# A four-layer convolution network on eight cores: 8x8 patches, depthwise products on quarters of the array, dense signs doubled on chip

## The chip, the cores and the metric

The kernel runs on the 8 cores of one Trainium2 chip, one image of the batch on each; the cores share nothing but the chip. The time is that of the slowest core, in microseconds of the device, as the median of several executions. TensorE (PE in the profile) multiplies, VectorE (DVE) and ScalarE (ACT) evict its results and make statistics, GpSimd (POOL) and SyncE (SP) issue most transfers.

## The reference

```python
def reference(x, L0.., L1_W, L2.., L3..):          # x: 8 x 32 x 384 x 384, float32
    x = x + depthwise(gn(x), w1, b1, w2, b2)       # layer 0
    x = x + dense(gn(x), W)                        # layer 1
    x = x + depthwise(gn(x), ...)                  # layers 2 and 3
    x = x + depthwise(gn(x), ...)
def gn(v):      # 16 groups of 2 channels: (v - mean) / sqrt(var + 1e-5)
def depthwise(v, w1, b1, w2, b2):
    kernels = relu(v.mean((2, 3)) @ w1 + b1) @ w2 + b2    # one 3x3 kernel for each image and channel
    return conv3x3(v, kernels)                            # pad 1, each channel by itself
def dense(v, W):
    return conv3x3(sign(v), sign(W))                      # 32 channels to 32, pad 1
```

(Written in short; the three depthwise layers have weights of their own.)

## The kernel before

The image (32 channels of 384x384 floats) stays in SBUF as `y`, [128, 32, 1152]: the 128 partitions are the pixels of one 16x8 patch (`S`=16, `R`=8), the free axis runs over the 48x24 patches, cut into three thirds of 384 (`KN`). Normalization is folded into the weights, so a depthwise convolution of one channel is a product of a 128x128 matrix (`w_center`, line 1015) with `y`, plus a product with what lies around the patch: 52 halo rows for each channel, of which a pair of channels takes 64 partitions each, so that their product (`w_halo`, line 1026) uses half of the array's rows. Each pair has 6 center and 6 halo products of 384 columns in fp32, whose results lie in six PSUM banks; ScalarE (`evict`, L578) and VectorE (L841, L844) copy them back into `y`.

Halo rows are shifted copies of `y` (of `x` in the first layer), made by DMA into a ring of three batches (`HALO_SLOTS`) of two pairs: `copy_halo` (L360) is called by SyncE for the sides, 12 DMAs a batch, and by GpSimd for the corners, 8 a batch. GpSimd then overwrites what lies outside the image by the channel's mean (`border`, L501), 8 strips on 24 or 48 columns a batch. In GpSimd's loop, a turn first issues the corners of batch b+3 and then fixes the borders of batch b+2.

VectorE builds the next batch's weights by predicated copies (L712) and products (L723) between its evictions, and in the second depthwise layer also takes the statistics of the pair before (L851). In the first depthwise layer TensorE adds up the sums of each evicted pair (`sign_sums`, L1006) between the centers and the halos of the next pair; ScalarE makes their mean (L585) and, ahead of its own eviction, the pair's sign planes (L600), which go to DRAM.

The dense layer works on six windows of four patch rows. SyncE loads a window's signs from DRAM (`load_signs`, L415) with channels on partitions in four groups of 32 pixel planes each. TensorE adds to each output tile the products with 32 or 64 rows (L1099) and the whole one (L1103), fp8; ScalarE evicts a whole window into `d_stage` (L638), VectorE transposes it in two pieces of 32x32 blocks (L919) and adds them to `y` together with GpSimd (L924, L524); statistics follow on VectorE (L894) and, for six channels, on ScalarE (L610, L618). The window's signs for the next but one come in once its products are done.

At the start `y` is loaded by 15 DMAs of a pair (two channels on 128 partitions, 9 KB each) and three for the last pair; at the end each evicted pair is stored by one DMA of ScalarE, the last pair in three pieces by SyncE (L465). Before each depthwise layer a chain of small steps makes the means, the hidden layer and the first weights (`first_weights`); `turn_over` are filler products of TensorE in that time.

## Time and profile before

| | us |
|---|---|
| median of 3 executions (slowest core) | 578.69 (578.37 to 579.87) |
| span of the profiled execution, core 4 | 577.1 |
| spans of the other cores in it | 572.8 to 576.5 |
| TensorE busy | 452.3 (78%) |
| weight loads of TensorE busy | 227.7 (39%) |
| VectorE busy | 338.0 (59%) |
| ScalarE busy | 231.4 (40%) |
| GpSimd busy | 253.7 (44%) |
| DMA | 73.34 MB in 47100 packets |

The profiled execution is a little shorter than the median of the timed ones. Busy shares are averages over stages that differ: by the span's start in us, loading and statistics of `x` up to 87 (with the first weights), the first depthwise layer to 190, the dense layer with its start and end to 339, the second depthwise layer to 442, the third to 573. DMA-issuing instructions are shown for GpSimd with a duration, but not counted as busy. TensorE has one record for each of the two passes of an fp32 product.

### The profile page before, as it was taken

To read this page: it belongs to the slowest core of one execution; us is meant where nothing else is said; L and a number is where in the kernel's file an instruction comes from. 1 tells how busy PE (TensorE), PEld (TensorE's weight loads), DVE (VectorE), ACT (ScalarE), POOL (GpSimd) and SP (SyncE) were. 2 spreads that over 40 slices of the span, in tenths; PEclk is the share of its full clock that TensorE was granted. 3 is DMA by queue.
4 is the path that set the end of the run, shared out by engine and by line. 5 is a ranking of instruction groups with operands and counts; after the bars stand their busy time and mean duration, and the time that the engine had idled before them with its cause. 6 is when DMAs were issued, how large, how long until landed. Compare 5 with 4: busy or idle time off the path is not lost.

```text
span 577.1 us, 7500 instructions; the slowest of 8 cores (572.8 to 577.1 us)
## 1 busy us (share of the span) xinstructions
PE 452.3 (78%) x2522; PEld 227.7 (39%) x2522; DVE 338.0 (59%) x898; ACT 231.4 (40%) x443; POOL 253.7 (44%) x417
## 2 busy tenths in 40 slices
PE   0000469999999749999994889999998999939866
PEld 0000245555555413333331445555554555425433
DVE  0535469776675201698889979867766844313301
ACT  0658714445554403457558603334332132212212
POOL 9400051666630000776665836757664253345220
PEclk9999989999999869999998899999999999969998
DMA  8999730444427365688800144444444567747644
GB/s 232 314 329 331 253 125 9 118 118 119 120 73 115 57 76 53 53 69 73 72 2 1 22 82 78 81 81 78 85 77 74 143 207 232 240 112 232 207 175 164
DMA packets 47100, 73.34 MB, mean 127 GB/s; under 512 B 34643, under 2 KB 37078, under 8 KB 43222
## 3 DMA queue, kind: packets, MB, share of 16 engines
q1 hardware_dynamic: 37168, 48.64, 42.7%
q10 hardware_dynamic: 2742, 17.99, 8.0%
q0 software_dynamic: 7152, 6.24, 3.6%
q8 instruction: 20, 0.33, 0.3%
q14 instruction: 18, 0.15, 0.1%
HBM read 33.73 MB, written 23.99 MB: 100 GB/s over the span
## 4 chain that ended last, share of the span: by engine, by line
PE 61%; DVE 13%; SPq 8%; DMA 7%; issue 7%; ACT 3%; ACTq 0%; DVEq 0%
PE acc L1015 33%; PE acc L1026 17%; PE acc L1099 7%; SPq L425 6%; DMA y<-x 5%; DVE arena L919 4%; DVE dense_stats L894 3%; ACT arena L638 2%; DMA arena<-signs 2%; SPq L430 1%; PE acc L1103 1%; DVE turned L705 1%; DVE agg L903 1%; DVE acc L712 1%; DVE arena L723 1%
## 5 line engine op out<-in xcount | busy, mean ns | idle before, releaser
L1015 PE MATMUL acc<-y,arena 128*128 128x384 f32 x576 | 202.7, 499 | 3.0 <-DVE arena L723 2.3
L578 ACT ACTIVATE y<-acc 128x768 f32<-128x768 f32 x99 | 76.2, 807 | 182.5 <-PE acc L1026 182.5
L1015 PEld LDWEIGHTS acc<-y,arena 128*128 128x128 f32 x576 | 105.1, 191 | 98.5 <-issue 27.2
L1026 PE MATMUL acc<-arena 64*128 64x384 f32 x576 | 109.9, 515 | 17.7 <-issue 17.7
L501 POOL TENSOR_SCALAR arena<-arena,cst,fill 128x24 f32<-128x24 f32 (+1 forms) x192 | 77.0, 421 | 102.6 <-issue 75.4
L971 PE MATMUL acc<-cst 128*128 128x384 f32 x96 | 40.8, 574 | 75.1 <-DMA y<-x 66.1
L524 POOL TENSOR_TENSOR y<-arena,y 128x1536 f32<-128x1536 f16 x18 | 64.9, 3632 | 74.2 <-DVE arena L919 74.2
L1099 PE MATMUL acc<-arena,wd_side 128*32 128x384 fp8e4 (+3 forms) x1104 | 77.9, 326 | 14.0 <-DMA arena<-signs 9.0
L1026 PEld LDWEIGHTS acc<-arena 64*128 64x128 f32 x576 | 53.9, 192 | 61.7 <-issue 37.0
L360 POOL DMA_DIRECT2D arena<-y x128 | 65.9, 522 | 25.7 <-PE acc L1026 24.8
L919 DVE STREAM_TRANSPOSE arena<-arena 128x1536 f32<-128x1536 f32 x12 | 34.8, 2954 | 44.7 <-ACT arena L638 44.7
L638 ACT ACTIVATE arena<-acc 128x768 f16<-128x768 f32 x48 | 35.7, 811 | 61.0 <-PE acc L1103 43.5
L844 DVE COPY y<-acc 128x768 f32<-128x768 f32 x15 | 14.4, 957 | 76.0 <-PE acc L1026 76.0
L971 PEld LDWEIGHTS acc<-cst 128*128 128x128 f32 x96 | 21.1, 226 | 89.4 <-issue 74.3
L1099 PEld LDWEIGHTS acc<-arena,wd_side 128*32 128x32 fp8e4 (+1 forms) x1104 | 28.3, 97 | 66.5 <-issue 49.9
L851 DVE BATCH_NORM_STATS2 arena<-y 128x6 f32<-128x384 f32 x102 | 48.3, 541 | 9.9 <-ACT y L578 8.2
L712 DVE COPY_PREDICATED acc<-masks,turned 128x64 f32<-128x64 uint8 (+1 forms) x153 | 41.1, 268 | 16.5 <-PE acc L1026 12.7
L360 POOL DMA_DIRECT2D arena<-x x64 | 33.0, 524 | 33.3 <-PE acc L1026 33.0
L841 DVE TENSOR_SCALAR_CACHE_REDUCE y<-acc 128x768 f32<-128x768 f32 x30 | 28.6, 957 | 29.3 <-PE acc L1026 29.3
L723 DVE TENSOR_TENSOR arena<-acc,near 128x128 f32<-128x128 f32 (+1 forms) x102 | 41.4, 485 | 1.8
L894 DVE BATCH_NORM_STATS2 dense_stats<-y 128x6 f32<-128x192 f32 x156 | 41.1, 340 | 0.6 <-DVE y L924 0.5
L600 ACT ACTIVATE arena<-y,neg_mean 128x1152 fp8e4<-128x1152 f32 (+2 forms) x34 | 38.8, 1192 | 0.5
(81 smaller groups left out, 273.3 us busy)
## 6 DMA issues: line engine op xcount, KB each, us to landing
y<-x SPq DMA_DIRECT2D x15, 1152.0 KB, 37.8
out<-y ACTq DMA_DIRECT2D x15, 1152.0 KB, 7.4
arena<-y SPq DMA_DIRECT2D x128, 70.5 KB
arena<-signs SPq DMA_DIRECT2D x20, 250.0 KB, 7.6
arena<-y SPq DMA_DIRECT2D x64, 71.9 KB
arena<-x SPq DMA_DIRECT2D x64, 70.5 KB
signs<-arena POOLq DMA_DIRECT2D x7, 625.0 KB, 4.5
arena<-x SPq DMA_DIRECT2D x32, 71.9 KB
```

Of the source, the lines that this page charges most:

```text
L360: eng.dma_start(halo[at:at + n, slot, :, d0:d0 + size], of[source:source + (n - 1) * step + 1:step, first + odd:first + odd + 3:2, s0:s0 + ...
L501: fix = nc.gpsimd.tensor_scalar(strips[kind], strips[kind], cst[:, C_INSIDE + kind:C_INSIDE + kind + 1], fill[:, d % 2, kind, pair:pair + ...
L524: nc.gpsimd.tensor_tensor(to, add, to, ALU.add).then_inc(pool_added, 1)
L578: nc.scalar.activation(y[:, 2 * g:2 * g + 2, k * KN:(k + 1) * KN], acc[:, 2 * k:2 * k + 2, 0:KN], ACT.Identity, accum_out=sums[:, g, k:k + ...
L638: nc.scalar.activation(to.rearrange("p u n -> p (u n)"), acc[:, bank:bank + 2, 0:KN], ACT.Copy).then_inc(dense_seen, 1)
L851: last = nc.vector.bn_stats(pair_stats[:, g % 2, e, k, :], y[:, 2 * g + e, k * KN:(k + 1) * KN])
L894: last = nc.vector.bn_stats(dense_stats[:, c, w, :], y[:, c, w * WN:(w + 1) * WN])
L919: nc.vector.transpose(d_in_pairs[n % D_SLOTS], d_stage_pairs[:, at:at + HN // 2])\
L971: nc.tensor.matmul(acc[:, 0, 0:KN], ones, cst[:, C_SEL:C_SEL + KN], start=True, stop=True)
L1015: nc.tensor.matmul(acc[:, 2 * k + odd, 0:KN], w_center[:, slot, 2 * q + odd, :], y[:, 2 * g + odd, k * KN:(k + 1) * KN], start=True, stop= ...
L1026: nc.tensor.matmul(acc[:, 2 * k + odd, 0:KN], w_halo[at, slot, q, :], halo[at, bt % HALO_SLOTS, q, k * KN:(k + 1) * KN], start=False, stop ...
L1099: nc.tensor.matmul(acc[at, first + t, u * WN:(u + count) * WN], weights, source(w, bi, 2 * t + u, count, di, dj), start=kind == 0, stop=False)
```

## The change

- **Layout.** The patch is 8x8 and each partition half holds one patch: the left patch of a 16x8 pair on one half and the right one on the other. The halo of a patch (36 rows) lies on the other half's partitions, each channel with 128 partitions of its own. Tables (`FIRST_ROWS`, `LATE_COLS`, ...) list the copies; the first layer has pixel orders and tables of its own.
- **Depthwise products** (`quarters`, L1011): each 128x128 or 64x128 product becomes products of 64 rows by 64 columns: the lower half of the rows for both patches, and, two groups later (`BEHIND`), the upper half. Six groups (a third of one channel) make a pair; 24 products for 12.
- **Halos.** Row copies go to GpSimd (6 DMAs a call in the late layers, 4 a pair or batch in the first), column copies to SyncE; the ring has 4 pairs in the first layer and 5 later, and each pair's border is released by itself. The row that carries the bias is set by a DMA after the dense layer (`ones_in`).
- **Loads and stores.** A pair of channels is loaded, and stored, by two DMAs of 64 partitions. The last pair is stored like the others.
- **Weights.** Center and halo weights of the first pair are both built before its first product; dense weights are built at the start instead of in the first layer. `w2` is loaded layer by layer by ScalarE.
- **First layer.** The sums for the signs are multiplied in two halves (L1028), after the 4th and 6th group of the next pair. ScalarE evicts the middle third of each pair, and the first third of every fourth; VectorE the rest.
- **Dense layer.** Four pixel rows of signs lie on the 128 partitions (the middle two loaded, the outer two copied from them in SBUF by `double_signs`, four DMAs), and one product of 128 rows by 64 columns covers all four rows and both output rows: 64 products a half window. ScalarE evicts half a window, VectorE transposes it, and only then ScalarE evicts the next.

GpSimd in the second depthwise layer. The names are those of the ring's copies (`halo_*`, `arena<-y`) and border fixes (L501, L555). Before:

```order
L360 DMA arena<-y 1x2x1127 [waits pool_added,ring_ready,dve_added,acc_full2]
L360 DMA arena<-y 1x2x1127
L360 DMA arena<-y 1x2x1129 x4
L360 DMA arena<-y 1x2x1127 x2
L501 TENSOR_SCALAR arena<-arena,cst,fill 128x24 [waits halo_corners1,halo_sides1,fill_ready]
L501 TENSOR_SCALAR arena<-arena,cst,fill 128x24 x3
L501 TENSOR_SCALAR arena<-arena,cst,fill 128x48 [waits pool_link]
L501 TENSOR_SCALAR arena<-arena,cst,fill 128x48 x3
```

And now:

```order
L381 DMA arena<-y 8x4x1128 [waits pool_added,dve_added,acc_full2]
L381 DMA arena<-y 8x4x1128 x3
L381 DMA arena<-y 2x4x1128 x2
L555 TENSOR_SCALAR arena<-arena,cst,fill 128x2x24 [waits halo_rows2,halo_cols2,fill_ready]
L555 TENSOR_SCALAR arena<-arena,cst,fill 128x2x24 x3
L555 TENSOR_SCALAR arena<-arena,cst,fill 128x96 [waits pool_link]
L555 TENSOR_SCALAR arena<-arena,cst,fill 128x96 x3
```

Where the fixes stood behind the copies of a later batch (semaphore 1 of 3), they now stand behind the copies of the same batch, which they wait for.

TensorE in the first depthwise layer. Before:

```order
L1015 MATMUL acc<-y,arena 128x384 [waits acc_free1]
L1015 MATMUL acc<-y,arena 128x384
L1015 MATMUL acc<-y,arena 128x384 [waits acc_free2]
L1015 MATMUL acc<-y,arena 128x384
L1006 MATMUL acc<-sums,cst 128x3 [waits acc_free2,neg_seen,acc_free1,acc_free0]
L1026 MATMUL acc<-arena 128x384 [waits center_added0,border_done,halo_w_ready]
```

And now:

```order
L1028 MATMUL acc<-sums,cst 64x3 [waits acc_free2,weights_ready,acc_free1,acc_free0]
L1028 MATMUL acc<-sums,cst 64x3
L1011 MATMUL acc<-arena 64x384 [waits acc_free2]
L1011 MATMUL acc<-y,arena 64x384
L1011 MATMUL acc<-y,arena 64x384 [waits first_half]
L1011 MATMUL acc<-arena 64x384 x2
L1011 MATMUL acc<-y,arena 64x384
L1011 MATMUL acc<-y,arena 64x384 [waits first_half]
L1011 MATMUL acc<-arena 64x384
L1028 MATMUL acc<-sums,cst 64x3 [waits neg_half]
L1028 MATMUL acc<-sums,cst 64x3
```

The sums stood between centers and halos; now their second half stands behind the last group of quarters of the pair, and each group's upper half waits for its lower half (`first_half`).

SyncE around the start of the dense layer, before:

```order
L415 DMA arena<-signs 4x32x125 [waits sign_out_top]
L415 DMA arena<-signs 4x32x125 x3
L401 DMA signs<-arena 128x4x500 [waits sign_ready]
L415 DMA arena<-signs 32x32x125 [waits acc_full2,sign_out_rest]
L415 DMA arena<-signs 32x32x125 x3
```

And now:

```order
L451 DMA arena<-signs 4x32x125 [waits sign_out_top]
L451 DMA arena<-signs 4x32x125 x3
L467 DMA arena<-arena 32x2x6000 [waits sign_loaded0]
L467 DMA arena<-arena 32x2x6000
L467 DMA arena<-arena 32x2x1975 x2
L426 DMA signs<-arena 128x4x500 [waits sign_ready]
L451 DMA arena<-signs 32x32x125 [waits acc_full2,sign_out_rest]
L451 DMA arena<-signs 32x32x125 x3
```

Between the last piece of window 0 and the writing of the remaining signs there are now four copies that wait for the loads of window 0.

The diff, cut to its core:

```diff
-HALO_SLOTS = 3
...
+EARLY_SLOTS = 4
+LATE_SLOTS = 5
+IN_FLIGHT = 3
+BANKS = 2 * THIRDS
+BEHIND = 2
...
+LATE_ROWS = [(HALF, 8, 8, 56, 1, -WS), (0, 8, 8, HALF + 56, 1, -WS),
+             (HALF + 1, 8, 8, 0, 1, WS), (1, 8, 8, HALF, 1, WS),
...
+             (6, 72, 2, 63, 57, -WS), (22, 72, 2, 7, 57, WS)]
+LATE_COLS = [(HALF + LEFT, 8, 8, HALF + 7, 8, -1), (LEFT, 8, 8, 7, 8, 0),
+             (HALF + RIGHT, 8, 8, HALF, 8, 0), (RIGHT, 8, 8, 0, 8, 1),
+             (HALF + 6, 1, 1, 127, 1, -WS - 1), (14, 1, 1, 56, 1, -WS + 1),
...
-    return "dve" if g > 0 and (d, k) in ((0, 0), (0, 2), (2, 1)) else "act"
+    if d == 0:
+        return "act" if k == 1 or (k == 0 and g % 4 == 0) else "dve"
+    return "dve" if d == 2 and k == 1 else "act"
...
-        def copy_halo(eng, kinds, bt, done):
...
+        def copy_halo(eng, kinds, d, first, count, done):
...
-                for odd in range(2):
-                    at = odd * HALF + row
-                    eng.dma_start(
-                        halo[at:at + n, slot, :, d0:d0 + size],
-                        of[source:source + (n - 1) * step + 1:step, first + odd:first + odd + 3:2, s0:s0 + size])\
-                        .then_inc(done[slot], 16)
+                eng.dma_start(
+                    halo[to:to + (n - 1) * to_step + 1:to_step, at:at + 2 * count, d0:d0 + size],
+                    of[source:source + (n - 1) * step + 1:step, chans, s0:s0 + size]).then_inc(done, 16)
...
+            def double_signs(w):
+                sp.wait_ge(sign_loaded[w % 2], 16 * 4 * (w // 2 + 1 + (FIRST_LOADS - 1) * (w % 2 == 0)))
+                of = sign_in[w % 2][:, 0:PLANES * PLANE].rearrange("p (h n) -> p h n", h=2)
+                row = 8 * PLANE
+                up, odd = of[0:SUBS], of[2 * SUBS:3 * SUBS]
+                down, even = of[3 * SUBS:P], of[SUBS:2 * SUBS]
+                for to, source in ((up[:, :, row:4 * row], odd[:, :, 0:3 * row]),
+                                   (down[:, :, 0:3 * row], even[:, :, row:4 * row]),
+                                   (up[:, :, PITCH:row], odd[:, :, 3 * row:4 * row - PITCH]),
+                                   (down[:, :, 3 * row:4 * row - PITCH], even[:, :, PITCH:row])):
+                    sp.dma_start(to, source).then_inc(sign_doubled[w % 2], 16)
...
-                sp.dma_start(y[:, at, :].rearrange("p c n -> p (c n)"),
-                             x[:, at].rearrange("p c g w -> p (c g w)")).then_inc(loaded[g], 16)
+                for patch in range(2):
+                    at = slice(HALF * (1 - patch), HALF * (2 - patch))
+                    sp.dma_start(y[at, 2 * g:2 * g + 2, :].rearrange("p c n -> p (c n)"),
+                                 patch_rows(x, patch, slice(2 * g, 2 * g + 2)).rearrange("m j c n -> m j (c n)"))\
+                        .then_inc(loaded[g], 16)
...
-                    for q in range(BATCH_PAIRS):
-                        of = halo[:, slot, q]
-                        by_patch = of.rearrange("p (g w) -> p g w", w=WS)
-                        strips = (of[:, 0:WS], of[:, N - WS:N], by_patch[:, :, 0], by_patch[:, :, WS - 1])
+                    for pair in range(b * BATCH_PAIRS, (b + 1) * BATCH_PAIRS):
+                        at = 2 * slot_of(d, pair)
+                        of = halo[:, at:at + 2]
+                        by_patch = of.rearrange("p c (g w) -> p c g w", w=WS)
+                        strips = (of[:, :, 0:WS], of[:, :, N - WS:N], by_patch[:, :, :, 0], by_patch[:, :, :, WS - 1])
...
-            for bt in range(HALO_SLOTS):
-                corners(bt)
+            rows(0)
+            rows(1)
...
+                    rows(first)
+                    rows(first + 1)
+                    pool.wait_ge(ones_in, 32)
+                border(first)
...
-                    if b + HALO_SLOTS < BATCHES or d == 1:
-                        corners(first + b + HALO_SLOTS)
+                    if b + 2 < BATCHES or d == 1:
+                        rows(first + b + 2)
                     if b + 2 < BATCHES:
                         border(first + b + 2)
...
+                for n in range(UNITS):
+                    w, second = n // D_HALVES, n % D_HALVES
+                    if n > 0:
+                        act.wait_ge(d_turned, n)
+                    for t in range(4):
+                        act.wait_ge(dense_full, 2 * (8 * n + 2 * (t + 1)))
+                        nc.scalar.activation(d_stage[:, 8 * t:8 * t + 8, :].rearrange("p u n -> p (u n)"),
+                                             acc[:, 2 * t:2 * t + 2, 0:KN], ACT.Copy).then_inc(dense_seen, 1)
...
-                if g < PAIRS - 1:
-                    wait_evicted(act, 2 * PAIRS + g + 1)
-                    at = slice(2 * g, 2 * g + 2)
-                    act.dma_start(out[:, at].rearrange("p c g w -> p (c g w)"),
-                                  y[:, at, :].rearrange("p c n -> p (c n)")).then_inc(stored[g], 16)
+                wait_evicted(act, 2 * PAIRS + g + 1)
+                for patch in range(2):
+                    act.dma_start(patch_rows(out, patch, slice(2 * g, 2 * g + 2)).rearrange("m j c n -> m j (c n)"),
+                                  y[HALF * patch:HALF * (patch + 1), 2 * g:2 * g + 2, :]
+                                  .rearrange("p c n -> p (c n)")).then_inc(stored[g], 16)
...
+                first = slice(0, BATCH_CH)
+                scale_taps(first)
+                turn(d, 0, first)
+                build(d, 0, 0, slice(0, 2))
+                turn(d, 1, first)
+                build(d, 1, 0, slice(0, 2)).then_inc(weights_ready, 2)
+                build(d, 0, 0, slice(2, BATCH_CH))
+                build(d, 1, 0, slice(2, BATCH_CH)).then_inc(weights_ready, 2)
+                rest = slice(BATCH_CH, C)
...
+                    turn_unit(w * D_HALVES)
+                    if w > 0:
                         window_stats(w - 1, 1)
-                    dve.wait_ge(dense_seen, 2 * GROUPS * (w + 1))
...
+            def quarters(d, n, upper):
+                g, k, odd = n // BANKS, n % BANKS // 2, n % 2
+                c = 2 * g + odd
+                rows = slice(upper * HALF, (upper + 1) * HALF)
+                own = weights[min(d, 1)][rows, g // BATCH_PAIRS % W_CHUNKS, :, c % BATCH_CH]
+                cols = slice(k * KN, (k + 1) * KN)
+                for patch in range(2):
+                    is_halo = (upper != patch) == (d > 0)
+                    moving = halo[rows, 2 * slot_of(d, g) + odd, cols] if is_halo else y[rows, c, cols]
+                    nc.tensor.matmul(acc[patch * HALF:(patch + 1) * HALF, 2 * k + odd, 0:KN], own[:, int(is_halo)],
+                                     moving, start=not upper, stop=bool(upper))\
+                        .then_inc(acc_full[k] if upper else first_half, 1)
...
+                    if n >= BEHIND:
+                        pe.wait_ge(first_half, 2 * (d * PAIRS * BANKS + n - BEHIND + 1))
+                        quarters(d, n - BEHIND, 1)
+                    if d == 0 and 0 < g < PAIRS and n % BANKS in (3, 5):
+                        sign_sums(g - 1, int(n % BANKS == 5))
```

## Rows read from the trace of the kernel before

**Rows 1.** Stretches: us, busy PE, PEld, DVE, ACT, POOL (counts), clock, DMA share, GB/s.
```profile
20.00:60.00 40.00, 0.00 (x0) 0.00 (x0) 17.93 (x43) 26.80 (x41) 1.03 (x3) 1.00 0.99 326
87.00:190.00 103.00, 102.07 (x405) 55.85 (x406) 71.13 (x195) 51.35 (x93) 43.92 (x97) 1.00 0.41 98
...
235.00:302.00 67.00, 62.35 (x800) 23.61 (x800) 56.49 (x107) 39.98 (x118) 44.10 (x13) 1.00 0.61 51
...
339.00:442.00 103.00, 100.57 (x388) 53.19 (x388) 79.44 (x224) 35.44 (x48) 64.83 (x140) 1.00 0.44 79
...
450.00:573.00 123.00, 104.85 (x384) 55.23 (x384) 44.48 (x113) 26.36 (x33) 42.53 (x96) 0.93 0.61 190
```
**Rows 2.** The chain that ended last, in order of time: start, duration, what.
```profile
200.26 9.06 DMA arena<-signs
209.37 5.09 PE acc L1099 x39
...
228.47 5.80 DVE arena L919 x2
...
359.04 4.07 PE acc L1015 x12
363.10 2.14 PE acc L1026 x12
...
504.71 9.02 issue
```
**Rows 3.** Timeline, first depthwise layer, one pair: start, duration, what, [idle before it].
```profile
182.56 0.28 PE L1006 MATMUL acc<-sums,cst 128*128 128x3 f32 x2
...
186.41 2.23 PEld L1015 LDWEIGHTS acc<-y,arena 128*128 128x128 f32 x8 [0.57 <-ACT y L578]
...
189.10 0.28 PE L1006 MATMUL acc<-sums,cst 128*128 128x3 f32 x2
```
**Rows 4.** Halo products of one pair (min/median/max ns); four dense products that start together.
```profile
L1026 PE MATMUL acc<-arena x12: 482/482/587, 350.6 to 352.3; 64*128 64x384 f32 x12
...
252.43 0.35 PE L1099 MATMUL acc<-arena,wd_side 128*32 128x384 fp8e4 x4 [0.98 <-ACT arena L638]
```
**Rows 5.** Groups of VectorE by form: busy us, mean ns, idle before.
```profile
L851 DVE BATCH_NORM_STATS2 arena<-y 128x6 f32<-128x384 f32 x102 | 48.3, 541 | 9.9 <-ACT y L578 8.2 <-DMA y<-x 1.7
...
L712 DVE COPY_PREDICATED acc<-masks,turned 128x128 f32<-128x128 uint8 x63 | 19.5, 310 | 14.2 <-PE acc L1026 12.7
L723 DVE TENSOR_TENSOR arena<-acc,near 128x128 f32<-128x128 f32 x60 | 18.6, 390 | 1.0
```
**Rows 6.** GpSimd's and halo copies' rows: timeline, groups by form, DMA queue 339 to 442.
```profile
393.14 4.12 POOL L360 DMA_DIRECT2D arena<-y  x8
401.04 3.41 POOL L501 TENSOR_SCALAR arena<-arena,cst,fill 128x24 f32<-128x24 f32 x8 [3.78 <-issue]
...
DMA to landing us min/median/max: 2.1/2.6/4.7
...
L501 POOL TENSOR_SCALAR arena<-arena,cst,fill 128x48 f32<-128x48 f32 x96 | 43.4, 480 | 2.4
L501 POOL TENSOR_SCALAR arena<-arena,cst,fill 128x24 f32<-128x24 f32 x96 | 33.6, 361 | 100.2 <-issue 75.4 <-DMA arena<-y 16.1 <-DVE fill L776 5.6
...
q1 hardware_dynamic: 2451, 7.42, 40.6%
```
**Rows 7.** Timeline of the dense layer's steady state, VectorE and ScalarE.
```profile
278.05 5.83 DVE L919 STREAM_TRANSPOSE arena<-arena 128x1536 f32<-128x1536 f32 x2 [1.98 <-ACT arena L638]
283.91 1.93 DVE L924 TENSOR_TENSOR y<-arena,y 128x1536 f32<-128x1536 f16 x1
285.77 6.84 DVE L894 BATCH_NORM_STATS2 dense_stats<-y 128x6 f32<-128x192 f32 x26
294.60 5.81 DVE L919 STREAM_TRANSPOSE arena<-arena 128x1536 f32<-128x1536 f32 x2 [1.98 <-ACT arena L638]
...
283.96 2.92 ACT L638 ACTIVATE arena<-acc 128x768 f16<-128x768 f32 x4 [3.88 <-DVE arena L919]
```

788 lines of the change are left out of this document (391 added, 397 removed).

## Prediction

> **What bounds the kernel now.** I read the views in this order: busy time by stretch, then the chain that ended last in order of time, then the timelines of the engines in each stage. In the table of stretches [rows 1] the reader is to see five stages: loading x at 0.99 of the DMA engines; the first depthwise layer with TensorE busy 102.1 of 103.0 us; the dense layer; the second and third depthwise layers with TensorE at 100.6 of 103.0 and 104.9 of 123.0 us. Taken alone this says "TensorE". The chain [rows 2] shows a pair of channels as 4.07 us of whole-array products and 2.14 us of halo products, 6.2 us, which is all of the second depthwise layer. Two other stages read differently. In the first depthwise layer the pair takes 6.54 us, from one start of L1006 to the next (182.56 to 189.10) [rows 3]: from the sums ScalarE makes the mean and two sign planes, only then evicts its third of the next pair, and TensorE resumes its centers at 186.41. And in the third layer the chain has 9.02 us of "issue" in front of halo products [rows 2], which is a wait for halos behind the output stores: that layer needs 7.7 us a pair.
>
> **Products in quarters.** Per pair there were 12 records of 339 ns (centers) and 12 of 178 ns (halos). The halos' 64-row products already ran two at a time: 12 records of 482 ns pass in 2.14 us [rows 2, 4], and 384 columns streamed twice at 2.4 GHz are 320 ns, so 178 ns each is two abreast. Four 32-column products of fp8 start together [rows 4]. Neither row shows four fp32 quarters. If they run four abreast, each of the 6 groups of a pair costs 4 x 2 x 320 / 4 = 640 ns, 3.9 us a pair; two abreast, 48 records x 178 ns = 8.5 us a pair; these are the bounds. I take 3.9, since rows and columns of the array overlap each by itself. TensorE then leaves the path of all three depthwise layers, and the question is what is late next.
>
> **First depthwise layer.** The loop of [rows 3] stays: L1006 to the mean, the sign planes, the eviction and TensorE's restart at 186.41, 3.85 us, then TensorE up to the next sums. That last part was 8 center products, 2.69 us; now it is the four groups of the second and third thirds, 4 x 0.645 = 2.58 us, because the upper half's sign product stands behind the last group. 6.43 against 6.54: 16 pairs give back 1.7 us at most. In four pairs ScalarE evicts one more third, about 1 us with its share of that 3.85: +4. Net +2.4 us. This is where most of TensorE's gain goes to nothing.
>
> **Second depthwise layer.** Three candidates. VectorE per pair: six statistics, 2.84 us (102 take 48.3, since they overlap), and two small aggregates that I put at 0.35, so 3.2 us; one set of weights for four channels, 3 predicated copies at 310 ns and 2 products at 390 ns, 1.75 us with gaps [rows 5]: 5.0 us a pair. TensorE: 3.9. GpSimd: before, it issued the corner copies of a batch (8 DMAs, 4.12 us, 0.52 each), then fixed the borders of a batch whose copies had been issued one turn earlier (3.41 us) [rows 6]. Now, word for word in the order, the six row copies of a batch are followed at once by that batch's own border fixes, so the flight of the copies is inside the loop. Issue: 6 x 0.52 = 3.1 us. Flight: at least 2.1 us after the last issue [rows 6]; the four row copies move 4 x 4 x 8 runs of 4.5 KB, 0.59 MB, and the halo copies before moved 7.42 MB in 40.6% of 16 engines over 103 us, 11.1 GB/s for an engine [rows 6]: 3.3 us on sixteen engines, 6.6 on eight. First data some 2 us after the start, so borders begin 5.9 to 9.2 us in; I take 7.3, the middle, since either number of engines fits the rows. Fixes: the same eight, of twice the elements; 24 and 48 elements took 361 and 480 ns [rows 6], so 48 and 96 take 0.48 and 0.72 (extrapolated): 4.9 us. Together 12.2 us a batch (10.8 to 14.1), above VectorE's 10.1 and TensorE's 7.8, and as long as the old batch of 12.4. With two batches prefetched, six turns of 12.2, one of 3.1 more for the batch cut in two, and the last batch: 99 us for 103. I count -4 (-15 to +8).
>
> **Third depthwise layer and end.** The same loop, with 18.9 MB of stores beside it. Before, 7.7 us a pair with TensorE waiting, so the layer was paced by halos and stores, and the change moves 288 halo rows for 208. Flight grows by about the factor by which the batch grew before (15.4 to 12.4) and more, as the share of engines was 0.61: L about 17 us, less two prefetched batches: 119 us for 122. Stores now go as two DMAs of 64 partitions each, and the last pair is stored whole after its last eviction instead of by thirds: +3 to +4 at the end, +2 for slower stores. Sum +3 (-15 to +22).
>
> **Weights ahead of the first product.** TensorE needed the first center weights alone; now it needs center and halo weights of the first pair: eleven more small VectorE operations of about 0.2 to 0.3 us, of the kind in [rows 5] but smaller, 2.6 us, three times: +7.8. Nothing covers them; TensorE waits with filler products.
>
> **Dense layer.** TensorE falls to 64 fp8 products a unit (half a window) for 92 and leaves the path. The new loop alternates: VectorE's transpose cannot start before ScalarE has evicted the unit, and ScalarE cannot evict the next before the transpose. Per window: transposes 2 x 2.92, eviction of a unit 2.92 and latencies 0.2, the add 1.93, sixteen statistics 4.2 [rows 7]; the other ten hide behind the eviction. That is 15.1 to 15.4, I take 15.3, where the window's period was 16.55 (278.05 to 294.60). The first transpose began 19.1 us after the first product (209.37 to 228.47) [rows 2]; now it needs half a window and one unit's eviction, 8 us: -11.1. Five periods: -6.8. The end of the layer gains 3 us, since only the last half was waited for before: in sum -14.9. Against that: SyncE waits for the whole window's signs, doubles them in SBUF (1 MB), and the rest of the signs and the second window queue behind that wait. The last piece of window 0 took 9.06 us to land [rows 2]; doubling adds a DMA latency of 2.1 to 2.6 us and 1 MB at 178 to 326 GB/s, 3.1 to 5.6: I take +6 before the dense layer and +5 for the second window, which TensorE needs 18 us in and which comes at about 23. For later windows a load of the kind in [rows 2], 9 us and two of issuing, and doubling, 6, stand against the 20 us or more until they are due (a window and a half at 15.3): free.
>
> **Loads by halves.** Every pair of channels is now loaded as two DMAs of 64 partitions on one queue. The rows show 326 GB/s with 128 partitions [rows 1] and, at the far end, 178 GB/s (11.1 x 16) for copies that touch 8 partitions a time [rows 6]. So 58 us of loads become 58 to 106. I take a quarter of the way, +12, because 9 KB runs over 64 partitions are nearer to the first row. The Trainium skill, "SBUF — State Buffer", section "Door 1: The DMA port swizzle", speaks against the change here: 64 partitions reach 8 of 16 ports, with 218 GB/s as the asymptote. By that rule alone the loads would take 87 us, +29; no row of this trace has such a load.
>
> **Sum.** +12 +7.8 +2.4 +11 -14.9 -4 +3 = +17.3 on the execution's own span of 577.1, 594.4; the three timed runs have a median of 578.69, 1.6 above the span, so 596.
>
> **Rivals.**
> (a) The copies land early and VectorE paces the second layer (10.1 us a batch), the third follows, and loads by halves cost nothing. For it: VectorE's 5.0 us a pair is the only hard floor, and copies were let through at 2.1 us when quiet. Against: own copies are waited for inside the loop. -11 -18 -12 -5: 550, faster.
> (b) Only the loads are free and the second window is not late: 596 - 17 = 579.
> (c) Quarters run two abreast. A quarter's product is two records, and if a record waits for its predecessor in order, the next quarter starts with the second record: 8.5 us a pair. First layer 3.85 + 5.7 = 9.55 us a pair, +45; second +37; third +17: 695. The halo rows speak against it: records of the two row halves start together although each half has two in a row. The Trainium skill, "TensorE: Matmul & The Clock Gate", Part 3, section The mechanism, states strict order of starts and ends; by its row of ten-fold speed for sixteen tiles it also expects (c) not to happen.
> (d) TensorE idles 2.6 of 6.5 us in the first layer and its clock falls to the lower level of 1.2 GHz, as it partly did in the third (0.93 granted on average over it) [rows 1]. The 2.58 us in the loop double: 16 x 2.6 = +41, 637, slower. It decides from the first gap that the clock does not survive; gaps of 1 us before dense products [rows 4] left it at 1.00 over 67 us [rows 1].
>
> **Chances.** Forecast (580 to 620) 0.42; (a) 0.25; (b) 0.10; (c) 0.10; (d) 0.13. The time is the likeliest case's, 596. The range 550 to 645 leaves out (c) and the lower part of (a), and reaches past (d). A measurement here can tell 0.3% from no change: faster by more (below 577) is (a), nearly half of (b) and the forecast's tail, 0.33; within, 0.05; slower 0.62.
>
> **What the new profile would show.** Quarters: 24 pairs of records in 3.9 to 4.3 us when nothing is waited for. First layer: 6.4 to 6.6 us between sign sums, with TensorE waiting for ScalarE's eviction. Second: GpSimd waiting for DMAs between the last row copy and the border, 11 to 14 us a batch; if VectorE has no idle time there instead, (a) holds. Dense: transposes apart by about 6 and 9 us. Loads: a DMA share near 1 with GB/s below 326. The forecast is wrong if the first layer's pair falls below 6 us, or if the border fixes follow the copies within 4 us.

## The result and the profile after

The changed kernel takes 652.1 us (median of 4; 644.4 to 658.0) where the kernel before takes 579.14 (578.37 to 579.87) beside it: a ratio of 1.120, with a 95% interval of 1.114 to 1.127. It is slower by 12%. The forecast said slower, by 3%, and its range ended at 645. The longest of the four executions, 658.0, was in a slower state of the chip; the ratio is made without it.

The profiled execution spans up to 642 us. The page of the profile is of core 2 (641.9 us), the rows by stretch and the timelines below are of core 7 (642.0). From the page: busy time, share of the span, instructions; then the granted clock and the GB/s of the transfers in 40 slices of 16 us:

```profile
PE 364.2 (57%) x3368; PEld 197.6 (31%) x3368; DVE 325.9 (51%) x919; ACT 231.3 (36%) x443; POOL 247.7 (39%) x370
...
PEclk9999996988897885888788769997976888878678
...
GB/s 191 198 206 265 272 210 41 98 117 119 120 117 122 76 84 104 115 134 132 131 131 2 76 109 106 105 110 108 103 83 46 112 225 203 213 163 200 156 178 221
```

TensorE's busy time fell from 78% to 57% of the span, and the mean clock of the eight cores from 0.956 to 0.964 down to 0.844 to 0.858. The busy time by stretch, to be held against [rows 1] (the columns are the same; 20 to 60 is the loading of x, then the first depthwise, the dense, the second and the third depthwise layer):

```profile
20.00:60.00 40.00, 0.00 (x0) 0.00 (x0) 21.88 (x56) 20.38 (x30) 0.00 (x0) 1.00 1.02 222
107.00:235.00 128.00, 83.77 (x888) 42.02 (x888) 52.00 (x147) 53.48 (x97) 43.50 (x87) 0.87 0.47 102
260.00:355.00 95.00, 61.40 (x768) 41.75 (x768) 73.47 (x139) 53.28 (x141) 54.30 (x16) 0.80 0.84 112
386.00:485.00 99.00, 74.29 (x768) 34.81 (x768) 74.41 (x215) 38.17 (x47) 59.54 (x118) 0.88 0.52 101
500.00:634.00 134.00, 84.39 (x768) 38.31 (x768) 42.85 (x138) 25.32 (x32) 44.69 (x90) 0.81 0.72 186
```

No engine is busy for more than four fifths of any layer; in every layer something is waited for. One core is not enough to compare stages, since the cores of one execution differ by up to 8 us (34 in the experiments). So the first and the last product of each layer were read on each of the eight cores; the table has the median of the cores for each stage, in us. Its last column is the last experiment below.

| stage | before | changed | forecast of the difference | combined3 |
|---|---|---|---|---|
| start to first product | 84.9 | 105.8 | +12 and +2.6 | 96.1 |
| first depthwise layer | 104.9 | 125.2 | +2.4 | 88.7 |
| to the first dense product | 19.2 | 25.4 | +6 | 27.4 |
| dense products | 100.8 | 93.9 | -14.9 with its end, +5 | 89.1 |
| to the second depthwise layer | 29.4 | 32.3 | +2.6 | 32.2 |
| second depthwise layer | 99.9 | 94.5 | -4 | 83.2 |
| to the third | 10.8 | 14.4 | +2.6 | 13.3 |
| third depthwise layer | 120.1 | 137.9 | +3 with the end | 125.3 |
| after the last product | 4.8 | 8.0 | (in the +3) | 8.6 |

Three stages carry the miss: the first layer (20 us for 2), the third with its end (21 us for 3), and the start (21 us for 15). The others came within about 3 us of their terms.

**What the timeline and the chain show.** TensorE's products are as cheap as forecast. The first rows are of the first layer, 0.32 us from one step to the next, twelve steps a pair of channels; the rows from 137.00 on are the same kind of records in the next pair (start, duration, what, idle before):

```profile
131.26 0.53 PE L1011 MATMUL acc<-arena 64*64 64x384 f32 x1 [2.40 <-ACT y L625]
...
131.65 0.49 PE L1011 MATMUL acc<-y,arena 64*64 64x384 f32 x2
...
131.97 0.49 PE L1011 MATMUL acc<-y,arena 64*64 64x384 f32 x2
...
134.22 3.78 POOL L555 TENSOR_SCALAR arena<-arena,cst,fill 128x48 f32<-128x48 f32 x8 [8.29 <-DMA arena<-x]
...
137.00 0.50 PE L1011 MATMUL acc<-arena 64*64 64x384 f32 x1 [2.81 <-issue]
...
138.55 0.86 PE L1011 MATMUL acc<-y,arena 64*64 64x384 f32 x2
...
139.19 0.86 PE L1011 MATMUL acc<-y,arena 64*64 64x384 f32 x2
```

Steps of 0.32 us are four quarters abreast, 3.9 us a pair. Then GpSimd, which waited 8.29 us for row and column copies from x, fixes the borders of two pairs until 138.0; TensorE starts on the first of these pairs at 137.00 after 2.81 us of waiting, and from 137.9 on its steps take 0.64 us: the lower of its two clock levels. In the pair before (131.26), which no border kept waiting, it waited 2.40 us for ScalarE and kept the higher level. I call such a pair a quiet one.

In the second and third layer the chain that ended last runs through GpSimd's own copies, batch after batch (start, duration, what):

```profile
406.91 2.13 POOL arena L381 x4
409.03 6.08 DMA arena<-y
...
415.31 1.65 POOL arena L555 x4
...
417.06 2.24 POOL arena L555 x4
...
419.82 2.13 POOL arena L381 x4
...
572.93 9.45 DMA arena<-y
...
589.01 10.73 DMA arena<-y
...
606.37 12.98 DMA arena<-y
```

That is 12.9 us a batch in the second layer (406.91 to 419.82; the forecast had 12.2), with 6.1 us of flight. In the third the three flights shown are 9.5 to 13 us, and over six batches, whose first flight starts at 523.43, a batch takes 16.6 us on average. In the dense layer the chain is SyncE's queue: load, doubling, next load (L451, L467):

```profile
280.91 9.39 DMA arena<-signs
...
291.58 1.28 SPq L467
...
292.90 1.50 SPq L467
...
295.07 0.66 SPq L451
...
295.77 1.14 SPq L451
...
296.95 8.95 DMA arena<-signs
```

16.0 us a window (280.91 to 296.95), because SyncE waits for one window's load before it doubles it, and the next window's load stands behind that.

### The profile page after: what moved, and what is told of

It is laid out like the page before. It is cut to its first block, busy times and chain, and to the rows that moved or that the text cites. A ratio compares the mean times of both kernels' runs of the same rounds, so it can differ in the third digit from the quotient of the medians.

```text
span 641.9 us, 9220 instructions; the slowest of 8 cores (633.9 to 642.0 us)
## 1 busy us (share of the span) xinstructions
PE 364.2 (57%) x3368; PEld 197.6 (31%) x3368; DVE 325.9 (51%) x919; ACT 231.3 (36%) x443; POOL 247.7 (39%) x370
## 4 chain that ended last, share of the span: by engine, by line
SPq 25%; DMA 24%; PE 19%; DVE 9%; ACT 8%; POOL 7%; issue 4%; ACTq 2%; POOLq 0%; DVEq 0%
PE acc L1011 15%; DMA arena<-y 10%; DMA arena<-signs 8%; SPq L381 8%; SPq L474 7%; ACT arena L649 4%; POOL arena L555 4%; SPq L481 4%; SPq L467 3%; POOL arena L381 3%; DMA signs<-arena 3%; DMA y<-x 3%; ACT y L625 2%; SPq L451 2%; ACTq L713 2%
## 5 line engine op out<-in xcount | busy, mean ns | idle before, releaser
L1011 PE MATMUL acc<-y,arena 64*64 64x384 f32 x1152 | 242.0, 566 | 85.0 <-POOL arena L555 61.8
L1011 PE MATMUL acc<-arena 64*64 64x384 f32 x1152 | 241.8, 566 | 39.6 <-ACT y L625 29.7
L555 POOL TENSOR_SCALAR arena<-arena,cst,fill 128x48 f32<-128x48 f32 (+1 forms) x192 | 90.1, 489 | 194.0 <-DMA arena<-y 119.8
L1011 PEld LDWEIGHTS acc<-y,arena 64*64 64x64 f32 x1152 | 104.6, 154 | 171.3 <-issue 128.8
L1011 PEld LDWEIGHTS acc<-arena 64*64 64x64 f32 x1152 | 96.1, 154 | 68.3 <-issue 36.0
L972 PE MATMUL acc<-b_sb,cst 128*128 128x288 f32 x126 | 48.3, 548 | 91.1 <-DMA y<-x 84.0
L1087 PE MATMUL acc<-arena,wd 128*64 128x384 fp8e4 (+2 forms) x768 | 62.3, 332 | 45.6 <-DMA arena<-arena 45.6
L381 POOL DMA_DIRECT2D arena<-y x114 | 62.3, 552 | 14.4 <-PE acc L1011 13.7
L1087 PEld LDWEIGHTS acc<-arena,wd 128*64 128x64 fp8e4 x768 | 42.3, 126 | 65.8 <-DMA arena<-arena 47.1
L865 DVE BATCH_NORM_STATS2 parts<-y 128x6 f32<-128x384 f32 x102 | 49.1, 545 | 9.2 <-ACT y L625 8.5
L898 DVE BATCH_NORM_STATS2 shared<-y 128x6 f32<-128x192 f32 x156 | 41.5, 347 | 0.6
L859 DVE COPY y<-acc 128x768 f32<-128x768 f32 x16 | 15.3, 957 | 48.3 <-PE acc L1011 48.3
L789 DVE BATCH_NORM_STATS2 parts<-y 128x6 f32<-128x384 f32 x45 | 22.0, 545 | 33.1 <-DMA y<-x 33.0
```

What stands on the lines that cost most here:

```text
L381: eng.dma_start(halo[to:to + (n - 1) * to_step + 1:to_step, at:at + 2 * count, d0:d0 + size], of[source:source + (n - 1) * step + 1:step, ...
L555: fix = nc.gpsimd.tensor_scalar(strips[kind], strips[kind], cst[:, inside:inside + 1], fill[:, d % 2, kind, pair:pair + 1], ALU.mult, ALU.add)
L865: last = nc.vector.bn_stats(pair_stats[:, g % 2, e, k, :], y[:, 2 * g + e, k * KN:(k + 1) * KN])
L898: last = nc.vector.bn_stats(dense_stats[:, c, w, :], y[:, c, w * WN:(w + 1) * WN])
L972: nc.tensor.matmul(acc[:, 0, 0:C * TAPS], ones, b2_sb[:], start=True, stop=True)
L1011: nc.tensor.matmul(acc[patch * HALF:(patch + 1) * HALF, 2 * k + odd, 0:KN], own[:, int(is_halo)], moving, start=not upper, stop=bool(upper))\
```

## The experiments

Every experiment is told by the same stage boundaries, as medians of the eight cores, unless a time of the whole kernel is named.

**1. One load for two** (whole_load). The edit, in SyncE's part:

```diff
-                for patch in range(2):
-                    at = slice(HALF * (1 - patch), HALF * (2 - patch))
-                    sp.dma_start(y[at, 2 * g:2 * g + 2, :].rearrange("p c n -> p (c n)"),
-                                 patch_rows(x, patch, slice(2 * g, 2 * g + 2)).rearrange("m j c n -> m j (c n)"))\
+                at = slice(2 * g, 2 * g + 2)
+                sp.dma_start(y[:, at, :].rearrange("p c n -> p (c n)"),
+                             x[:, at].rearrange("p c g w -> p (c g w)")).then_inc(loaded[g], 16)
```

> The changed kernel with one load of 128 partitions for each pair of channels in place of two of 64; the pixels of the left and right patch come in exchanged, so the values differ from the reference and only the time counts. In the changed kernel the first product of the first layer starts at 107.3 us, at 86.4 before the change. Theory: copies of 64 partitions move 222 GB/s where 128 move 326, and that is most of the later start: the first product comes at 92 +- 3 us and nothing else changes, so the span falls by 15 us. Rival: the loads are late for another reason (weights built first, halo copies in the way): first product at 104 or later.

The first product comes at 89.8 us for 105.8, the other stages are within 2.3 us of the changed kernel's, and the time falls to 627.6. In the stretch from 20 to 60 us the rate went from 222 to 289 GB/s (last number; 326 in [rows 1]):

```profile
20.00:60.00 40.00, 0.00 (x0) 0.00 (x0) 26.98 (x68) 28.26 (x44) 0.00 (x0) 1.00 1.00 289
```

So the halved loads cost 16 us. What is left to the 84.9 of before is 4.9 us, and not all of it is the longer building of the first weights (forecast: 2.6). From the end of the last statistic of x to the first product it is 10.6 us before the change, 11.7 in the changed kernel and 11.9 here (medians of the cores): about 1 us more. The last statistic itself ends at 75.0, 94.3 and 77.8 us, so even whole loads end 2.8 us later than before; why is not shown.

**2. The first layer's ring by the pair** (l0_pair). GpSimd's loop, in short:

```diff
-                    if b + 2 < BATCHES or d == 1:
-                        rows(first + b + 2)
-                    if b + 2 < BATCHES:
-                        border(first + b + 2)
+                for pair in range(PAIRS):
+                    if pair + ahead < PAIRS:
+                        rows(d, pair + ahead)
...
+                    if pair + fixed < PAIRS:
+                        border(d, [pair + fixed])
```

> The changed kernel, but in the first layer GpSimd issues the row copies and fixes the borders pair by pair, one pair behind the copies, instead of two pairs at once. Theory 1 (the ring's loop of copy, flight and border fix paces the layer and TensorE waits for it in every second batch): the first layer, 127.9 us from first to last product, falls to about 108, 6.6 us a pair, and the granted clock there rises from 0.87 to 0.95 or more. Theory 2 (TensorE's clock fell because of its idle time for ScalarE, and that costs the time): the pairs stay at 7.5 us or more, the layer at 120 or more, with the clock below 0.9.

The layer takes 119.4 us for 125.2: 5.8 us less, and neither the 108 of theory 1 nor quite the 120 of theory 2. From one sign sum to the next it is now 6.7 us in three pairs of four, as theory 1 has it, and 10.6 in the fourth. The clock stays at 0.87 over 105 to 220 us, as theory 2 has it. TensorE in its timeline, the first product after ScalarE's eviction, in a quiet pair and in the fourth:

```profile
139.27 0.53 PE L1063 MATMUL acc<-arena 64*64 64x384 f32 x1 [1.49 <-ACT y L677]
...
146.06 0.87 PE L1063 MATMUL acc<-arena 64*64 64x384 f32 x1 [3.86 <-ACT y L677]
```

Every fourth pair is where ScalarE evicts a second third (`g % 4 == 0`). TensorE waits 3.86 us for it in one piece and its clock is at the lower level after that. The layer has three such pairs (4, 8 and 12, counted from 0; pair 0 takes no longer than a quiet one), 11.6 us together. I had priced this third at 1 us in four pairs; it takes 3.9 in three.

**3. Filler products there** (l0_fill), eight at the start of each pair:

```diff
+                        if d == 0 and n % BANKS == 0 and 1 < g < PAIRS:
+                            pe.wait_ge(neg_seen, g - 1)
+                            for _ in range(8):
+                                nc.tensor.matmul(acc[:, 6, 416:512], ones, b2_sb[:, 0:96], start=True, stop=True)
```

> The version with rows and borders by the pair in the first layer, with 8 filler products of TensorE (96 columns, nobody reads them) at the start of each pair, in time that TensorE otherwise waits. Theory A (every fourth pair takes 10.6 us because TensorE's clock drops to half after its wait for ScalarE's second eviction): the clock stays at 1.00 in the layer, those pairs take 7.7 to 8.5, the layer 110 to 113. Theory B (it is ScalarE's extra work itself that costs): the pairs stay at 10 or more and the layer at 118 or more.

Busy time and clock from 105 to 220 us, with the fillers, then without (l0_pair):

```profile
105.00:220.00 115.00, 98.48 (x1049) 61.79 (x1048) 54.63 (x162) 50.33 (x91) 59.49 (x116) 0.96 0.40 111
```
```profile
105.00:220.00 115.00, 77.62 (x821) 38.66 (x823) 53.80 (x161) 49.05 (x88) 59.09 (x116) 0.87 0.40 111
```

The clock goes from 0.87 to 0.96, the fourth pair from 10.6 to 8.3 us, the quiet ones from 6.7 to 7.1 (the fillers' own time), the layer from 119.4 to 115.8. Beside the quiet pairs of the same run, the eviction of a second third now costs 1.2 us (8.3 against 7.1), about what the prediction put down for the work. The other 2.7 of the 3.9 us went with the clock, as theory A says: an estimate of 8 us for the three pairs. The layer ended above A's 110 to 113 because the fillers are not free: 0.36 us in each quiet pair.

**4. No eviction on ScalarE** (l0_dve), on top of experiment 2:

```diff
-        return "act" if k == 1 or (k == 0 and g % 4 == 0) else "dve"
+        return "dve"
```

> The version with rows and borders by the pair in the first layer, and all its evictions on VectorE; ScalarE only makes signs there. In l0_pair the layer takes 119.4 us (median of the cores): 6.69 us a pair, and 10.6 in the pairs in which ScalarE evicts two thirds. Theory (the loop of sums, sign planes and ScalarE's eviction sets the 6.69): with VectorE's 3.1 us of evictions and 1.9 of weights a pair the layer falls to 83 to 90 us, unless the ring of four pairs is late, then up to 100. Rival (TensorE itself needs more than 5.5 us a pair there, waits or not): 105 or more.

109.3 us: neither. The loop through ScalarE is gone from the chain, and another limit stood right behind it, SyncE (start, duration, what):

```profile
145.68 0.66 SPq L410
...
146.38 1.02 SPq L410
...
151.99 0.56 SPq L410
...
152.59 0.66 SPq L410
```

Ten issues from 145.68 to 152.59, 6.9 us, one pair's columns, and the next pair's follow without a gap.

**5. Columns counted by the pair** (l0_cols), on top of experiment 4; a border no longer waits for the columns of its neighbour:

```diff
-                for bt in sorted({d * BATCHES + pair // BATCH_PAIRS for pair in pairs}):
-                    pool.wait_ge(halo_cols[bt % IN_FLIGHT], 16 * copies_until(bt))
+                for u in sorted({col_unit_with(d, pair) for pair in pairs}):
+                    pool.wait_ge(halo_cols[u % ROW_SEMS], 16 * cols_until(u))
```

> The version with rows and borders by the pair and evictions on VectorE in the first layer, and now the column copies counted pair by pair too: until here a border waited for the columns of both pairs of its batch. All ten column copies of a pair stay on SyncE's queue. In l0_dve the layer takes 109.3 us (median of the cores). Theory (SyncE's issue, ten times 0.65 us, is the pace): 104 to 109 us. Rival (the border's wait for the second pair's columns was the pace): 84 to 95 us.

105.6 us, 6.6 a pair, with SyncE's issues the largest part of the chain: the issue of ten copies is the pace, as the theory has it.

**6. The late rings by the pair** (late_pair), experiment 2's edit for the second and third layer, with borders two pairs behind the copies (`BY_PAIR = (False, True, True)`).

> The changed kernel, but in the second and third depthwise layers GpSimd issues the row copies pair by pair as each slot of the ring comes free and fixes borders two pairs behind them. Theory (GpSimd stands still for the flight of its own copies, 12.9 us a batch): the second depthwise layer falls from 99 us to 84 to 88, VectorE's 5 us a pair; the third from 134 to 115 to 122, paced by stores. Rival (the flight of the copies and SyncE's own issue set the pace, whoever waits): second layer 95 or more, third 130 or more.

The second layer takes 83.0 us for 94.5, the third 123.8 for 137.9, the whole 622.1. Both layers had stood in GpSimd's wait for its own copies. The third is 2 us above what was expected. In the second layer the chain now runs mostly through GpSimd's issues and border fixes, without its wait for them.

**7. The rest of the signs first** (dense_order):

```diff
-            double_signs(0)
 
             sp.wait_ge(sign_ready, PAIRS)
             write_signs(sp, BATCHES - 1, slice(PLANE // 2, STAGED // 2), sign_out_rest)
+            double_signs(0)
```

> The changed kernel, but SyncE writes the rest of the signs to memory before it waits for the loads of window 0 and doubles them, not behind that. Theory: SyncE's queue of write, load and double is the chain of the dense layer. The second window's first product, 20.9 us after the first window's, comes at 15 to 17 us, the later windows stay at 15.4 to 16 us apart, and the dense layer loses 4 to 6 us of its 94.4. Rival (ScalarE and VectorE pace the layer at 15.3 us a window): the later windows then close up and the layer's length changes by less than 2 us.

89.2 us for 93.9. The second window's first product comes 15.8 us after the first's, for 20.2 (medians of the cores), and the later windows stay at 15.7 to 15.9. So SyncE's order made the second window late. That its queue also sets the later windows is read from the chain, which still runs through loads and doublings there, and was not tried: it lies too close to the 15.3 us forecast for ScalarE and VectorE to be told from them by this run.

**8. Loads on two queues** (queues). The edit: the left patches' loads stay with SyncE, the right ones' are issued by GpSimd ahead of its memsets.

```diff
+            load_patch(pool, 1)
             nc.gpsimd.memset(part(0, A_W[0], F32), 1.0).then_inc(cleared, 1)
```

> The changed kernel, with x still loaded as two copies of 64 partitions for each pair of channels, but the left patches on SyncE's queue and the right ones on GpSimd's, side by side. In the changed kernel the first product comes at 105.8 us (median of the cores), with one copy of 128 partitions at 89.8. Theory (a copy of 64 partitions reaches half of what the memory takes, two at a time reach all): 90 to 93 us and about 320 GB/s. Rival (the copies are slow by their shape, on any queue): 103 or later, 222 GB/s.

97.3 us for 105.8, at 276 GB/s in the stretch from 20 to 60: half of the loss comes back, not all. Two copies of 64 partitions side by side are better than one after the other, and less than one of 128.

**9. Stores of every fourth partition** (spread_stores):

```diff
-                for patch in range(2):
-                    act.dma_start(patch_rows(out, patch, slice(2 * g, 2 * g + 2)).rearrange("m j c n -> m j (c n)"),
-                                  y[HALF * patch:HALF * (patch + 1), 2 * g:2 * g + 2, :]
+                for j in range(4):
+                    act.dma_start(
+                        out.rearrange("(m h j) c g w -> j h m (c g w)", h=2, j=4)[j][:, :, 2 * g * N:(2 * g + 2) * N],
+                        y[j:P:4, 2 * g:2 * g + 2, :].rearrange("p c n -> p (c n)")).then_inc(stored[g], 16)
```

> The changed kernel with each pair's output stored as four copies of 32 partitions, every fourth one, so that a copy reads from all over the 128 partitions, in place of two copies of 64 neighbouring ones. Theory (copies of 64 neighbours are slow in the stores as in the loads, and the third depthwise layer and its end pay for it): the end after the last product falls from 8.0 us (median of the cores) to 5 to 6, the third layer from 137.9 to 128 to 134. Rival (that layer is paced by GpSimd's wait for its halo copies, whatever the stores do): layer within 2 us of 137.9, only the end falls.

Both expectations fell: the third layer takes 333.3 us, the end 72.8, the kernel 907.5. The transfers from 520 to 840 us (busy tenths of the 16 DMA engines and GB/s in 40 slices; then the queue of the stores):

```profile
DMA  1271114141111153111127111118111111111111
GB/s 60 81 154 52 53 53 117 55 117 54 53 53 53 55 130 95 54 53 55 54 79 154 57 53 54 55 56 178 54 53 55 53 55 54 54 53 53 55 53 53
...
q10 hardware_dynamic: 1777, 15.41, 11.4%
```

Most slices are one tenth busy at 53 to 55 GB/s. The packet records of the stores' queue in this stretch say more: two packets are in flight for 83% of it and hardly ever more than three, where the changed kernel's stores in the same layer have up to sixteen and more. That is what two of the sixteen engines would do. The copy's outermost loop has two steps here (`h`) where that of the changed kernel's stores has sixteen (`m`). The counts match, but no run changed this loop alone, and the question of the experiment, whether neighbouring partitions make the stores slow, stays open.

**10. Two combinations.** `combined` puts experiments 2, 4, 6, 7 and 8 together, with the right patches stored on GpSimd's queue. `combined2` adds what experiment 9 was to show, stores the last pair by thirds, and moves the loads of the right patches and four of ten column copies to ScalarE's queue.

> All that the experiments point to: rows and borders by the pair in all depthwise layers, evictions of the first layer on VectorE, loads on two queues, the stores of the right patches on GpSimd's queue, the rest of the signs written ahead. If the gains add up by stage: first product at 91, first layer 87, to the dense layer 22, dense layer 89, to the second depthwise layer 32, second 83, 13, third 115 to 122, end 6 to 8: span 540 to 552, faster than the kernel before the change by 4 to 6%. If the ring or the queues give it back: 570 or more.

> The combined version, changed in four places that lie in different stages: in the first layer the last 4 of the 10 column copies of a pair go to ScalarE's queue (SyncE's 10 issues of 0.65 us are what I now take as the limit there); the right patches of x are loaded on ScalarE's queue, not GpSimd's; stores are four copies of every fourth partition on ScalarE's queue; the last pair is stored by thirds. Theory: first layer 110.3 to 86 to 94 us; first product 94.7 to 90 to 92; third layer 119.7 to 110 to 117; end 12.3 to 6 or less. Span 584 to 545 to 555, and faster than the kernel before the change by 3 to 6%. Rival (the flight of the first layer's copies, not their issue, is the limit): first layer 103 or more, span 565 or more.

`combined` takes 592.0 us, 1.025 of the kernel before (1.021 to 1.029): the late and dense stages came as expected (89.1, 83.7, 119.7), the first layer stayed at 110.3 with SyncE's issue, and the end took 12.3. `combined2` takes 847.4 us, ratio 1.466 (1.461 to 1.472), from the stores of experiment 9 (third layer 330.9). Its first layer is 107.0 although SyncE issues only six copies a pair: there the borders still waited for the columns of two pairs. Its first product came at 112.2 for 94.7, so the loads are worse off there. Whether the queue is the reason is not shown: ScalarE issued them one by one between its statistics, only four pairs ahead.

**11. Combined3.** `combined` with columns counted by the pair, six of ten column copies on SyncE and four on ScalarE, SyncE's first column copies behind the loads, and the last pair stored by thirds. Two lines of it:

```diff
+                        copy_halo(act, FIRST_COLS[SP_COLS:], 0, ahead, 1,
+                                  halo_cols[col_unit_with(0, ahead) % ROW_SEMS])
```

> The first combined version (loads on SyncE's and GpSimd's queues, two stores on ScalarE's and GpSimd's) with columns counted pair by pair in the first layer and the last 4 of their 10 copies on ScalarE's queue, SyncE's first column copies behind the loads, and the last pair stored by thirds. Theory: the first layer falls from 110.3 us to 84 to 90; first product 92 to 94; the end 12.3 to 7 or less; the span to 548 to 558, faster than the kernel before the change by 2.5 to 4.5%. Rival (the flight of the copies from memory is the limit of the ring of four pairs): first layer 100 or more, span 568 or more, about the time before the change.

572.5 us (median of 10), ratio 0.992 (0.989 to 0.995) to the kernel before: 0.8% faster than the kernel before and 12% faster than the changed one, with the gain on the kernel before below the 2.5% expected. The first layer is down to 88.7 us. Its chain is VectorE's evictions and one group of products, 5.05 us a pair (118.61 to 123.66 to 128.68):

```profile
118.61 1.61 PE acc L1106 x16
120.25 0.96 DVE y L949 x2
...
122.64 0.89 DVE y L949 x2
...
123.66 1.61 PE acc L1106 x16
125.30 0.96 DVE y L949 x2
...
127.66 0.88 DVE y L949 x2
...
128.68 1.61 PE acc L1106 x16
```

SyncE's issue alone (experiment 5) and the shared wait alone (`combined2`) each held the layer at 105 to 107; it fell when both were gone. (`combined2` and `combined3` also differ in loads and stores, which lie in other stages, and in SyncE's first column copies.) The start (96.1), the third layer (125.3) and the end (8.6) stayed above what was expected of them.

## Why the prediction missed, point by point

- **Quarters four abreast: right.** 3.9 us a pair, as forecast; rival (c) is out. The gain is real and goes nowhere, since no depthwise layer is paced by TensorE afterwards.
- **First depthwise layer: wrong, and the main step that failed.** The text says "The loop of [rows 3] stays" and looks for nothing else: +2.4 us, where the layer grew by 20.3. The loop does stay, at 6.7 us in a quiet pair for the forecast 6.43, which is some 3 us. Two costs were put at nothing. The new ring of that layer never went through the reckoning that was made for the second: on core 7 a turn of GpSimd has 2.1 us of issues, 8.1 to 10.2 of waiting for copies and 3.8 to 4.1 of fixes, and the turns are 15 to 18 us apart, against the 13.4 us that two pairs take. Taking that away gave 5.8 us (experiment 2). And the eviction of a second third, "about 1 us", +4 in all, takes 11.6 us in three pairs: the work was priced right (1.2 us with fillers), the clock that falls with it was left out, about 8 us (experiment 3).
- **Rival (d), the clock: the mechanism is there, with another place and size.** It has the clock fall in every pair, from a wait of 2.6 us. In l0_pair, over the eight cores, 63 of 73 waits of 2.2 to 2.6 us left the clock at its higher level and 10 were followed by the lower one; all 24 waits of 3.4 us or more were followed by the lower one. In the changed kernel 17 of 40 such shorter waits were. So it struck in some pairs, not in all sixteen, and the length of one wait does not decide it. Its 637 us lay nearest to the result, for a cause that was only part of it.
- **Loads by halves: right mechanism, wrong size.** The step "I take a quarter of the way, +12" chose between two rows, neither of which has such a load; it measured 16 us (experiment 1). The Trainium skill, "SBUF — State Buffer", section "Door 1: The DMA port swizzle", names about 218 GB/s for 64 partitions. The trace agrees in part: the GB/s row of the profile's page (core 2) has 191 to 206 in the first three slices of 16 us, but 265 and 272 in the next two; the 222 of core 7 is the mean over 20 to 60 us. The estimate of +29 worked out from the skill's figure took all loads at that rate. Why they ran faster later is not shown.
- **Second depthwise layer: right, by its own mechanism.** 12.9 us a batch for 12.2, -5.4 for -4, and experiment 6 shows that it was GpSimd's wait for its own copies. Rival (a), in which VectorE or GpSimd's work paces it, is what came out once that wait was removed: 83.0 us, 5.2 a pair.
- **Third layer and end: wrong size, and the other step that failed.** "L about 17 us" for a batch was right (16.6 on average), but the sum built on it, "less two prefetched batches: 119 us", was not: the layer took 137.9, as long as 8.3 such batches and not 7, so too much was credited to prefetching. The in-order wait is worth 14.1 us of it (experiment 6), with flights of 9.5 to 13 us beside the stores for 6.1 without them. The end took 3.2 us more for a forecast of 3 to 4.
- **Dense layer: half right.** The forecast +5 for a late second window is there: the first window's products start at 260.4 us and the second's at 281.2. But "for later windows ... free" was wrong: SyncE's wait for each load, doubling and next load make a chain of 16.0 us a window, just longer than the 15.3 forecast for ScalarE and VectorE. The layer gained 6.9 us, and 4.7 more in experiment 7. The sum of -14.9 also has two slips: five periods shorter by 16.55 - 15.3 are 6.3 us, not 6.8, and the 3 us that the end "gains" are counted in it as a loss.
- **Weights, gap to the dense layer:** for the three times 2.6, about +1 behind the last statistic of x, +2.9 and +3.6 in the other two gaps; +6.2 for +6.
- **The range** ended at 645 because it let few terms go wrong at once, and here the first layer, the third layer and the loads all came out longer. Neither sign that the forecast named for being wrong appeared, a pair of the first layer below 6 us or fixes within 4 us of the copies: neither of them looked at that layer's ring.

Not settled: why x comes in later in combined3 than with one load of 128 partitions (its last statistic ends at 83.5 us for 77.8, nearly all of the 6 us between their first products), why its third layer takes 125.3 us for the 119.7 of `combined`, and how much the lower clock costs in the second and third layer, where no fillers were tried.

## What to carry to other kernels

A ring of buffers has a loop time: release, issue, flight, fix-up, use. Put every stage's ring through that sum, also where another engine seems to set the pace, and count the issues on each queue; three limits within 0.3 us of each other (ScalarE's loop 6.7 us a pair, SyncE's ten issues 6.6 to 6.9, the shared wait 6.7) hide behind one another. Each of the last two, removed alone, left the first layer above 105 us; with both gone it took 88.7. An in-order engine that issues copies and then waits for the same copies pays their flight in every turn: let the wait lag one or two turns behind the issue.

## What was not expected of the hardware

Copies whose outermost loop had two steps ran at 53 to 55 GB/s with two packets in flight, where the same layer with sixteen steps had up to sixteen and more, and that layer's transfers together ran at 186 GB/s. In l0_pair TensorE's clock kept its higher level after 63 of 73 waits of 2.2 to 2.6 us and fell with each of 24 waits of 3.4 or more; at the lower level a step took 0.64 us for 0.32. From 20 to 60 us, loads of 64 neighbouring partitions ran at 222 GB/s one after the other and at 276 side by side from two queues, where those of 128 had 289 in whole_load and 326 in the kernel before.
